# Equivariant message stage of a graph network: direction products in PSUM with one reduce, one-hots from ScalarE

### What does this kernel compute?

```python
ss = s1[senders]                    # 32 scalars of the sending node
vs = v1[senders]                    # 32 x 3 vectors of the sending node
yv = edge_sh[:, 1:4]                # a direction for each edge
m_v_tp = ss[:, :, None] * yv[:, None, :]
m_s_tp = jnp.einsum('emi,ei->em', vs, yv) * INV_SQRT3
w = silu(radial_embedding @ W_r1 * 8 ** -0.5) @ W_r2 * 8 ** -0.5
w_ss, w_vs, w_vt, w_st = jnp.split(w, 4, axis=1)
m_s = jnp.concatenate([ss * w_ss, m_s_tp * w_st], axis=1)
m_v = jnp.concatenate([vs * w_vs[:, :, None], m_v_tp * w_vt[:, :, None]], axis=1)
S = segment_sum(m_s, receivers)     # V likewise
```

### What was edited?

ScalarE makes the one-hots as relu(1 - (place - lane)^2): four `Square` activations for each group, one per tile with the place as bias, then one `Relu` over all four. VectorE's comparison goes, and the ramp's copy in PSUM with it. `product` moves from two SBUF buffers to one PSUM buffer, and the two additions that made `dot` become one `tensor_reduce` over the three directions. A new VectorE stage copies the group's record to PSUM, and the directions `y` of `product` and of the last message multiply are read from that copy.

```diff
-        product = ph.sbuf("product", [SLOTS, 2, GROUP, 3, MUL])
+        distance = ph.sbuf("distance", [SLOTS, 2, GROUP, LANES])
...
-        ramp = ph.psum("ramp", [128, 512])
+        own = ph.psum("own", [128, 512])
+        product = own[:, 0:GROUP * 3 * MUL].rearrange("p (j i k) -> p j i k", j=GROUP, i=3)
+        again = own[:, GROUP * 3 * MUL:].rearrange("p (s j w) -> p s j w", s=2, j=GROUP)
...
+            def find_distances(k, s, used):
+                act.wait_ge(onehot_ready, free(k, 2))
+                act.nop(nofuse=True)
+                for j in range(GROUP):
+                    last = act.activation(distance[:, s % 2, j, :], m.ramp[:, 1:1 + LANES], ACT.Square, scale=-1.0,
+                                          bias=m.record[:, ds(k * GROUP + j, 1), 1])
+                last.then_inc(distance_ready, 1)
+
+            def match(k, s, used):
+                act.wait_ge(distance_ready, made(k))
+                act.nop(nofuse=True)
+                act.wait_ge(summed, free(k, DEEP))
+                act.nop(nofuse=True)
+                act.activation(onehot[:, s, :, :], distance[:, s % 2, :, :], ACT.Relu, scale=-1.0,
+                               bias=m.ones[:, 0:1]).then_inc(onehot_ready, 1)
...
-                                   (2, copy_record), (3, copy_turned), (4, silu), (0, copy_block)],
+                                   (2, copy_record), (1, find_distances), (3, copy_turned), (2, match), (4, silu),
+                                   (0, copy_block)],
...
-                y = record[:, s, :, 5:8].unsqueeze(3).to_broadcast([SLOTS, GROUP, 3, MUL])
+                dve.wait_ge(record_again, made(k))
+                dve.nop(nofuse=True)
+                y = again[:, p, :, 5:8].unsqueeze(3).to_broadcast([SLOTS, GROUP, 3, MUL])
...
-                dve.tensor_tensor(product[:, p, :, :, :], vectors, y, ALU.mult).then_inc(product_ready, 1)
+                dve.tensor_tensor(product, vectors, y, ALU.mult).then_inc(product_ready, 1)
...
-                dve.tensor_tensor(dot[:, p, :, :], product[:, p, :, 0, :], product[:, p, :, 1, :], ALU.add)\
-                    .then_inc(dot_begun, 1)
+                dve.tensor_reduce(dot[:, p, :, :], product.rearrange("p j i k -> p j k i"), AX.X, ALU.add)\
+                    .then_inc(dot_ready, 1)
...
-                dve.tensor_tensor(dot[:, p, :, :], dot[:, p, :, :], product[:, p, :, 2, :], ALU.add)\
-                    .then_inc(dot_ready, 1)
...
+            def copy_record_again(k, s, used):
+                dve.wait_ge(products, free(k, 2))
+                dve.nop(nofuse=True)
+                dve.tensor_copy(again[:, s % 2, :, :], m.record[:, ds(k * GROUP, GROUP), :]).then_inc(record_again, 1)
...
-                (2, match_stage(dve, ramp, onehot, receiver_places(m), onehot_ready, summed, DEEP)), (3, finish), (5, add),
+                (2, copy_record_again), (3, finish), (5, add),
```

More of the change, by code:

```diff
@@ L1128, in equivariant_messages @@
         (index_ready, onehot_ready, record_ready, record_turned, turned_ready, hidden_summed, hidden_ready,
-         weights_made, products, product_ready, dot_begun, dot_ready, messages_ready, summed, first_added, added,
+         weights_made, products, product_ready, dot_ready, messages_ready, summed, first_added, added,
          cleared) = (
@@ L1132, in equivariant_messages @@
                                 "hidden_summed", "hidden_ready", "weights_made", "products", "product_ready",
-                                "dot_begun", "dot_ready", "messages_ready", "summed", "first_added", "added",
+                                "dot_ready", "messages_ready", "summed", "first_added", "added",
                                 "cleared"))
@@ L1138, in equivariant_messages @@
         record = ph.sbuf("record", [SLOTS, DEEP, GROUP, RECORD])
+        distance = ph.sbuf("distance", [SLOTS, 2, GROUP, LANES])
+        distance_ready = ph.sem("distance_ready")
         turned = ph.sbuf("turned", [GROUP * RECORD, 2, SLOTS])
@@ L1149, in equivariant_messages @@
         skip_bank = ph.psum("skip_bank", [128, 512])
-        ramp = ph.psum("ramp", [128, 512])
-        ramp_ready = ph.sem("ramp_ready")
+        own = ph.psum("own", [128, 512])
+        product = own[:, 0:GROUP * 3 * MUL].rearrange("p (j i k) -> p j i k", j=GROUP, i=3)
+        again = own[:, GROUP * 3 * MUL:].rearrange("p (s j w) -> p s j w", s=2, j=GROUP)
+        record_again = ph.sem("record_again")
         block = ph.block()
@@ L1158, in _ @@
         def _(act):
-            for s in (index_ready, record_ready, turned_ready, hidden_ready):
+            for s in (index_ready, record_ready, turned_ready, hidden_ready, onehot_ready, distance_ready):
                 act.sem_inc(s, CREDIT)
@@ L1248, in _ @@
             chain = Chain(dve, species_step)
-            dve.tensor_copy(ramp[:, 0:LANES], m.ramp[:, 1:1 + LANES]).then_inc(ramp_ready, 1)
-            dve.wait_ge(ramp_ready, 1)
-            for s in (onehot_ready, products, product_ready, dot_begun, dot_ready, messages_ready, first_added):
+            for s in (products, product_ready, dot_ready, messages_ready, first_added, record_again):
                 dve.sem_inc(s, CREDIT)
@@ L1314, in end_dot @@
                 scalars, vectors, y, (w_ss, w_vs, w_vt, w_st), halves = parts(k, s)
-                dve.wait_ge(dot_begun, made(k))
+                dve.wait_ge(dot_ready, made(k))
                 dve.nop(nofuse=True)
-                dve.tensor_tensor(dot[:, p, :, :], dot[:, p, :, :], product[:, p, :, 2, :], ALU.add)\
-                    .then_inc(dot_ready, 1)
                 dve.tensor_tensor(halves[:, :, :, 1, :], scalar_vt[:, p, :, :].unsqueeze(2).to_broadcast(
```

### What did one profiled run look like?

One profiled execution on the slowest core, in us unless ns is written; L12 is line 12 of the kernel. 1 busy time (PEld: TensorE's weight loads), 2 busy tenths in 40 slices (PEclk: granted clock), 3 DMA queues, 4 the chain that ended last, 5 costly groups with the idle time before them and its releaser, 6 DMA issues. The chain is left out here.

```text
span 7780.0 us, 155319 instructions
## 1 busy us (share of the span) xinstructions
PE 5323.1 (68%) x27545; PEld 4214.2 (54%) x27546; DVE 5422.5 (70%) x17374; ACT 2236.5 (29%) x9078; POOL 5517.1 (71%) x5788
## 2 busy tenths in 40 slices
PE   0399714444478888866666477777688888677776
PEld 0155313333344444555555477776578777576775
DVE  9999822222278888766666677777677777677776
ACT  1288600000021111222222233333333333333333
POOL 5777777777657777567777477777477776577774
PEclk9999855555578888789999778888677777688887
DMA  1000021111111111133333222222122222122221
GB/s 75 6 7 7 7 76 53 53 53 53 47 48 51 51 51 51 43 99 105 105 105 105 69 55 55 55 55 55 45 54 54 54 54 50 49 55 55 55 55 42
DMA packets 210121, 430.19 MB, mean 55 GB/s; under 512 B 96110, under 2 KB 112073, under 8 KB 208766
## 3 DMA queue, kind: packets, MB, share of 16 engines
q0 software_dynamic: 198080, 392.29, 18.9%
q1 hardware_dynamic: 11560, 31.55, 1.1%
q10 hardware_dynamic: 144, 3.41, 0.1%
HBM read 402.34 MB, written 24.53 MB: 55 GB/s over the span
## 5 line engine op out<-in xcount | busy, mean ns | idle before, releaser
L591 POOL DMA_INDIRECT gat_rows<-gat_table,gat_index x2496 | 2355.3, 944 | 968.4 <-issue 693.6
L591 POOL DMA_INDIRECT attention_rows<-attention_table,attention_index x832 | 786.2, 945 | 344.9 <-issue 253.0
L591 POOL DMA_INDIRECT equivariant_rows<-equivariant_table,equivariant_index x832 | 809.2, 973 | 307.7 <-issue 246.6
L591 POOL DMA_INDIRECT gin_rows<-in_x,gin_index x832 | 794.3, 955 | 267.5 <-issue 252.3
L395 POOL DMA_INDIRECT edges_by_receiver<-record,index x781 | 762.5, 976 | 285.6 <-issue 237.2
L653 PE MATMUL gat_sums<-gat_rows,gat_weighted 128*125 128x129 f32 x4992 | 944.2, 349 | 22.2 <-DVE gat_weighted L2156 11.2
L653 PE MATMUL gin_sums<-gin_rows,gin_onehot 128*125 128x128 f32 x1664 | 424.4, 434 | 758.9 <-DMA gin_rows<-in_x,gin_index 740.2
L2037 PE MATMUL gat_turned_bank<-ident,gat_other 128*125 128x128 f32 x2496 | 534.1, 346 | 593.1 <-DVE gat_other L2085 591.1
L653 PEld LDWEIGHTS gat_sums<-gat_rows,gat_weighted 128*125 128x125 f32 x4992 | 845.7, 254 | 97.2 <-DVE gat_weighted L2156 92.9
L653 PEld LDWEIGHTS gin_sums<-gin_rows,gin_onehot 128*125 128x125 f32 x1664 | 363.9, 322 | 819.3 <-DMA gin_rows<-in_x,gin_index 800.7
L2053 PEld LDWEIGHTS gat_terms_bank<-node_terms,gat_turned 125*128 125x128 f32 x4992 | 756.8, 231 | 0.0
(11 more groups left out here) (387 smaller groups left out, 10566.7 us busy)
## 6 DMA issues: line engine op xcount, KB each, us to landing
gat_rows<-gat_table,gat_index POOLq DMA_INDIRECT x2496
gin_rows<-in_x,gin_index POOLq DMA_INDIRECT x832, 2.5
equivariant_rows<-equivariant_table,equivariant_index POOLq DMA_INDIRECT x832, 2.5
attention_rows<-attention_table,attention_index POOLq DMA_INDIRECT x832
edges_by_receiver<-record,index POOLq DMA_INDIRECT x782, 2.1
records<-edges_by_receiver SPq DMA_DIRECT2D x1, 6400.0 KB, 19.2
gat_table<-h SPq DMA_DIRECT2D x12, 383.8 KB
edges_by_receiver<-records SPq DMA_DIRECT2D x1, 3328.0 KB, 20.9
```

What stands on the lines that cost most here:

```text
L591: pool.indirect_dma_start(out=rows[:, j, :], out_offset=None, in_=table, in_offset=bass.IndirectOffsetOnAxis(ap=index[:, j:j + 1], axis=0))\
```

### What were the times without the change?

| | before |
|---|---|
| time, median of 3 runs | 7780.38 us (7778.92 to 7783.39) |
| the profiled execution's own time | 7781.67 us |
| its span | 7780.0 us |
| busy, whole span | PE 68%, DVE 70%, ACT 29%, POOL 71% |
| equivariant message stage | 2185 to 3252 us |
| busy in that stage, of 1067.00 us | PE 933.19, DVE 863.56, ACT 172.87, POOL 809.16 us |
| granted TensorE clock in that stage | 0.80 |

### Did it help?

Change in run time: -0.36%.

The changed kernel took 7754.94 us (median of 7 runs, 7748.38 to 7757.78) against 7783.1 us for the kernel before on the same chip (7 runs, 7778.92 to 7786.03): a ratio of 0.9964, 95% interval 0.9952 to 0.9975, or 28.2 us less with an interval of about 19 to 37 us. The profiled execution took a span of 7746.8 us, against 7780.0.

What follows compares the result with a forecast made beforehand. GpSimd was taken to pace the stage: gathers 809.2 us plus issue idle 246.6 us, 1055.8 of 1067 us. Gathers shortened by 832 x 28 ns, 23 us, with start and tail unchanged, gave 7757 us, within 7748 to 7776.

Steps and rivals of the forecast that it cites:

- What bounds the stage: Stage's 1067 us: GpSimd's 832 gathers take 809.2 us, idle between them 246.6; VectorE waits 128.6 us for rows before `product`.
- The collision: Gathers beginning under VectorE's SBUF-only operations run long, 1.15 us in one case; operands in PSUM bring 973 ns to about 945.
- Its form: In the loop's VectorE operations, interference arises when VectorE works on SBUF alone, as in a multiply with inputs and output there.
- The size: Over the stage's gathers: 832 x 28 ns, 23 us less, each falling to about 945 ns.
- The start and the tail stay as they are.: The start and the tail were to be unchanged, with no gain or loss there.
- VectorE's own operations: Per group VectorE loses 0.67 us one-hots and a 0.29 us addition, gains a 0.2 us copy and a somewhat longer reduce.
- 2.6 us a group: ScalarE's busy time in the stage, up from 0.83 us: four `Square`s at about 0.3 us, `Relu` about 0.6; off the path.
- The way to be slower: Two table loads of 1283 ns per group on ScalarE, about 7840 us; slower by over 0.2% had chance 0.09.
- The smaller miss: Collisions move to VectorE's new copy or the reduce, and little is won; within 0.2% had chance 0.17.

### Why was the prediction right?

The main cause of the measured 28.2 us: in the kernel before, gathers by indirect DMA, which pace this stage, were held up when they began under a VectorE operation with two SBUF inputs that had more than 0.12 us left to run, and the change gave each such operation an operand in PSUM or made it a one-input reduce. The gathers' sum fell by 24.2 us in the first pair of profiles (809.2 to 785.0) and by 29.3 us in the second (815.3 to 786.0).

- **What bounds the stage.** The prediction took GpSimd's gathers and the fixed idle time between them as the pace, and VectorE as waiting. Right: the idle time between gathers was 253.3 us in both kernels, VectorE's wait for rows grew from 128.6 to 187.7 us. Moving only the one-hots took 14% of VectorE's busy time away (813 to 699 us in 1000 us) and left the time where it was (+3.1 us, interval -2 to +13).
- **The collision.** It was read from one pair of trace lines, a 1.15 us gather that began 0.22 us into an all-SBUF multiply. Right, and shown by one operand: in the changed kernel with only the last multiply's directions put back into SBUF, 22.1 us of gather time came back; with only that operand moved to PSUM in the kernel before, gathers fell from 973 to 953 ns and the time by 23.3 us.
- **Its form.** The prediction took it for a matter of two inputs and output all lying in SBUF. Half right: two SBUF inputs are needed, and SBUF at both ends is not enough. A reduce from SBUF to SBUF, one input, held up nothing (785.0 us of gathers, none over 961 ns). Whether the output's home matters beside two SBUF inputs was not tried.
- **The size.** 23 us was forecast from the mean of 973 against 945 ns; the gathers gave 24.2, the time 28.2. The mis-sized term is the excess in the kernel before: a single profile read as a constant. It was 23.7 us in one profile of the kernel before and 29.9 in another, as it depends on where in a group the gathers and the operations meet. How the rest of the 28.2 us divides over the program is not resolved: outside this stage single profiles differ by more than that (from the attention layer's last gather to the end 3401.7 and 3401.9 us before, 3396.8 and 3406.2 after).
- **"The start and the tail stay as they are."** Missed slightly. From the start of the last gather to that of the attention layer's first it took 92.8 and 93.6 us in the two profiles of before, 88.9 and 89.6 after. The kernels with a part of the change had 91.2 to 94.6; the one with the PSUM operands and the reduce alone had 92.8 and was still 29.8 us faster than before. What makes these 4 us was not tried; it stays open.
- **VectorE's own operations.** The reduce was forecast "somewhat longer" than the addition it replaces, 0.29 us. It took 0.56 us, nearly twice as long. Off the path it cost nothing: VectorE was busy 73 us less in 1000 (813 to 741).
- **ScalarE.** Forecast at 2.6 us a group from an estimate of 0.3 us a `Square`; the trace has 1.26 us for four of them and 0.71 for the `Relu`, 2.5 us of busy time a group in all (525.7 us in 1067). That is under the gathers' 5.0 us, and off the path.
- **The way to be slower.** It was that `Square` or `Relu` would need another function table than `Silu`. The stage has one table load of 1283 ns after, as before. The smaller miss it named, collisions that move to the reduce, did not come either: 114 gathers of the changed kernel started where the reduce could have held them, and none of these took over 0.953 us.

The Trainium skill, page "SBUF — State Buffer", section "Who interferes with whom", states that a VectorE instruction with two SBUF inputs contends with a GpSimd instruction that reads SBUF, and one with at most one SBUF input, outside the two-port modes, does not. The traces agree: a gather that began under the last multiply took 1.09 us when both inputs lay in SBUF, 0.95 us when one did. The same section reports a probe in which `tensor_tensor` did not stall a DMA, and infers as the reason that descriptor generation needs the write interface. For these gathers, which take their indices from a tile in SBUF, the measurement says otherwise: up to 0.36 us each. That it is the reading of the indices that is blocked would fit the fact that nothing is lost when the operation ends within the gather's first 0.12 us, but no run here took the index read away.

### What carries over to other kernels?

Where GpSimd's indirect DMAs set the pace, compare the maximum of their durations with the median (here 1278 to 944 ns), and look in the timeline at what VectorE runs when a long one starts; giving one of its two SBUF inputs a home in PSUM cost a 0.22 us copy a group and, for the worst of the four operations alone, gained 23 us here. Taking work off an engine that waits does not pay by itself: the one-hots on ScalarE alone gained nothing (7793.2 against 7790.1 us). The size of such a gain depends on where gathers and operations happen to meet, so read it from more than one profile.

### What was not expected of the hardware?

- Whoever is first holds the other up. All 255 lengthened gathers of the kernel before began at least 0.045 us after the operation that held them. Where a gather began up to 0.044 us after VectorE's first addition of `dot` (27 cases in that profile), the gather took its 0.94 to 0.95 us and the addition 0.32 to 0.37 us instead of 0.29.
- Only the start of a gather is open to this. In the kernel with the one-hots alone moved, a gather that began at 2800.55 us took 0.94 us although the `product` multiply, with two SBUF inputs, began 0.20 us after it and took its usual 0.56 us.
- A less busy VectorE need not collide less. The last multiply with two SBUF inputs held up 166 and 165 gathers in the two profiles of the kernel before, where VectorE was busy 813 and 811 us of 1000, and 195 and 190 in the two kernels with the one-hots on ScalarE, at 699 and 726 us.
